# Twenty-five thirds of the 5x5 taps placed in and behind the front of the next image, a second layer norm three strips deep, and the routing matmuls ahead of two convolution taps

**Profile.** The page is one execution under the profiler, slowest core; times in us unless marked ns, Lnnn a source line. Parts: engine busy times, 40 slices in busy tenths (PEclk is TensorE's granted clock), DMA queues, the critical chain, the costliest instruction groups (busy, mean ns, idle before and its releaser), DMA issues. The chain is left out here.

```text
span 11255.5 us, 195330 instructions
## 1 busy us (share of the span) xinstructions
PE 8691.5 (77%) x61658; PEld 3730.4 (33%) x61658; DVE 9132.4 (81%) x11355; ACT 5942.0 (53%) x10997; POOL 6006.6 (53%) x3646
## 2 busy tenths in 40 slices
PE   5888888888888888778777878777777777777750
PEld 3444444444444444422222222222222222222210
DVE  6667666666666666589999999999999999999974
ACT  4555444545454545455555555555555555555542
POOL 2222222222222222178787787887878878787860
PEclk9999999999999999888988888898888988888875
DMA  2222222222222222111111111111111111111129
GB/s 63 64 64 64 64 62 61 63 62 62 62 63 62 63 62 64 47 36 39 33 36 38 32 39 33 36 39 31 39 33 37 37 33 39 33 37 38 32 64 233
DMA packets 865727, 590.60 MB, mean 52 GB/s; under 512 B 622705, under 2 KB 725105, under 8 KB 860497
## 3 DMA queue, kind: packets, MB, share of 16 engines
q1 hardware_dynamic: 761424, 423.61, 16.6%
q0 software_dynamic: 49152, 100.76, 2.5%
q10 hardware_dynamic: 54016, 51.91, 1.6%
HBM read 109.27 MB, written 103.81 MB: 19 GB/s over the span
## 5 line engine op out<-in xcount | busy, mean ns | idle before, releaser
L1079 POOL TENSOR_TENSOR b_hh<-b_hh,b_cn 128x1024 f32<-128x1024 f32 x1600 | 3831.8, 2411 | 1043.3 <-DVE b_hh L1334 1042.0
L1334 DVE TENSOR_TENSOR_SCAN b_hh<-b_dA,b_ub 128x512 f32<-128x512 f32 x3200 | 3870.6, 1210 | 0.0
L231 POOL DMA_DIRECT2D kvsel<-kv x1536 | 1103.0, 721 | 3443.2 <-issue 2619.4
L1203 ACT ACTIVATE b_dA<-b_db,b_negA 128x448 f32<-128x448 f32 x3200 | 1976.9, 633 | 1745.8 <-PE b_db L1428 1737.9
L1326 DVE TENSOR_TENSOR b_ub<-b_ub,b_bn 128x512 f32<-128x512 f32 x3200 | 2177.6, 681 | 367.7 <-PE b_ub L1428 350.9
L1428 PE MATMUL b_ub<-b_rows,b_pick 96*64 96x512 bf16 x6400 | 1405.7, 441 | 995.9 <-DVE b_hh L1334 954.9
L1428 PE MATMUL b_db<-b_rows,b_pick 96*64 96x512 bf16 x6400 | 1270.1, 420 | 218.6 <-ACT b_dA L1203 215.1
L1428 PEld LDWEIGHTS b_ub<-b_rows,b_pick 96*64 96x64 bf16 x6400 | 360.1, 110 | 3179.3 <-DVE b_hh L1334 2521.7
L341 ACT ACTIVATE prob<-score,nmax 128x256 f32<-128x256 f32 (+1 forms) x1600 | 735.6, 471 | 917.2 <-DVE nmax L447 834.4
L475 DVE SCALAR_TENSOR_TENSOR oacc<-vpad,vec,oacc 128x1064 f32<-128x1064 f32 x921 | 1152.3, 1295 | 0.0
L1464 PE MATMUL b_acc<-b_hh,b_gather 64*32 64x512 f32 x12800 | 1045.3, 716 | 3.4 <-POOL b_hh L1079 3.4
(11 more groups left out here) (175 smaller groups left out, 12141.7 us busy)
## 6 DMA issues: line engine op xcount, KB each, us to landing
b_rows<-b_term SPq DMA_DIRECT2D x2400, 64.0 KB, 2.0
kvsel<-kv SPq DMA_DIRECT2D x1600, 64.0 KB, 2.0
kvsel<-kv POOLq DMA_DIRECT2D x1536, 64.0 KB, 2.0
xpad<-in_x SPq DMA_DIRECT2D x18, 1568.0 KB, 10.6
ys<-ysb ACTq DMA_DIRECT2D x16, 1600.0 KB, 10.0
b_yc<-ys SPq DMA_DIRECT2D x100, 256.0 KB, 2.7
xr<-b_xo SPq DMA_DIRECT2D x100, 256.0 KB, 2.1
x<-x3pad SPq DMA_DIRECT2D x16, 1568.0 KB, 18.1
```

Source lines behind the costliest of these rows:

```text
L231: eng.dma_start(kvsel[:, slot, j, :, WPIX * t:WPIX * (t + 1)].unsqueeze(1), kv[:, bass.ds(at[t], 1), :, :]).then_inc((s_kv, s_kg)[j][slot] ...
L1079: nc.gpsimd.tensor_tensor(out=now, in0=now, in1=cn[:, par, :].unsqueeze(1).broadcast_to([C, 2, HT]), op=ALU.mult).then_inc(s_pm, 1)
L1203: nc.scalar.activation(later(dA[:, k % DEEP, :]), later(db[k % 2][:, :]), ACT.Exp, scale=negA[:, 8 * q + e:8 * q + e + 1]).then_inc(s_a, 1)
L1334: nc.vector.tensor_tensor_scan(hh[:, k // 2 % PDEEP, HT * (k % 2):HT * (k % 2 + 1)], dA[:, k % DEEP, :], ub[(UNITS * par + k) % 3][:, :], ...
```

**Starting point.**

| | us |
|---|---|
| median of 3 runs | 11258.98 |
| lowest and highest | 11227.84, 11259.8 |
| the profiled execution | 11257.59 |
| its span in the profile | 11255.5 |
| busy in the span: VectorE (DVE) | 9132.4 (81%) |
| TensorE matmul (PE) | 8691.5 (77%) |
| GpSimd (POOL) | 6006.6 (53%) |
| ScalarE (ACT) | 5942.0 (53%) |

**Reference program.**

```python
x = x + _dwconv(x, pos_w, pos_b)                       # 3x3, per channel
xh = x.transpose(0, 2, 3, 1)
y = _ln(xh, ln1_g, ln1_b)
qkv = y @ qkv_w + qkv_b
...
logits = jnp.einsum('bpc,bqc->bpq', q_win * SCALE, k_win)   # 49 windows of 8x8 pixels
_, idx = jax.lax.top_k(logits, TOPK)                        # TOPK = 4
...
att = jnp.einsum('bpqhd,bpkhd->bphqk', q_pix * SCALE, k_sel)
att = jax.nn.softmax(att, axis=-1)
o = jnp.einsum('bphqk,bpkhd->bpqhd', att, v_sel).reshape(B, P2, W2, C)
...
lepe = _dwconv(v_img, lepe_w, lepe_b)                  # 5x5, per channel: 25 taps
o = (o + lepe) @ wo_w + wo_b
xh = xh + o
z = _ln(xh, ln2_g, ln2_b)
z = jax.nn.gelu(z @ mlp_w1 + mlp_b1, approximate=False) @ mlp_w2 + mlp_b2
xh = xh + z
```

**Modification.**

- The 60 thirds get an explicit order (`ORDER`), in which a third may come as soon as the strips of values that it reads are written. Five follow strip 3 of the front, five strip 4, five strip 5 and two strip 6; eight come behind the search for the top four. The 35 others stand beside 24 of the pairs, one or two to a pair. A third now waits for the third of the same rows one tap before it, wherever that stands in the order; before, the three thirds of a tap took turns.
- The second layer norm has three buffers for the centred strip, its squares and the scale, and two for the variance and its logarithm. ScalarE squares strip s + 2 behind the scale of strip s, and TensorE's list is `var(s)`, `project(s + 3)`, `cen(s + 2)`. It takes two more PSUM banks that the MLP uses, so the first hidden matmuls wait for their release.
- The means of the windows come ahead of two convolution matmuls that stood before them. Two stay between means and logits.

```diff
--- before.py
+++ after.py
@@ -67,16 +67,41 @@
         upper = [ctx.enter_context(nc.psum_tensor(f"upper{i}", [C, 512], FP32)) for i in range(2)]
 
 
+
         PTAP = 5
         VTAP = LEPE_TAPS - PTAP
         CUTS = (0, 19, 38, H)
         THIRDS = len(CUTS) - 1
         LEPES = VTAP * THIRDS
-        EARLY, EACH = 4 * THIRDS, 2
+        SLOTTED, EARLY = {3: 5, 4: 5, 5: 5, 6: 2}, 25
+        PACE = (LEPES - EARLY) / 24
+
+        def values_for(part):
+
+            return min(-(-(CUTS[part + 1] + 2) // WS), H // WS)
+
+        def order():
+
+            left = [0] * THIRDS
+            out = []
+
+            def take(n, strips):
+                for _ in range(n):
+                    part = min((x for x in range(THIRDS) if values_for(x) <= strips and left[x] < VTAP),
+                               key=lambda x: (left[x], x))
+                    out.append((left[part], part))
+                    left[part] += 1
+
+            for s in sorted(SLOTTED):
+                take(SLOTTED[s], s)
+            take(LEPES - len(out), H // WS)
+            return out
+
+        ORDER = order()
 
         def taken(p):
 
-            return min(EARLY + EACH * (p + 1), LEPES)
+            return min(EARLY + int(PACE * (p + 1) + 0.999), LEPES)
 
         bank = [score[:, i] for i in range(HEADS)]
         bank += [turn[:, HEADS * i:HEADS * (i + 1)].rearrange("c j m -> c (j m)") for i in range(2)]
@@ -108,9 +133,9 @@
         x3pad = sb("x3pad", [C, H + 2, W + 2])
         ysb = sb("ysb", [C, SPX])
 
-        sq = sb("sq", [C, 2, STRIP])
-        lnv = sb("lnv", [C, STRIP])
-        rstd = sb("rstd", [C, 2, STRIP])
+        sq = sb("sq", [C, 3, STRIP])
+        lnv = sb("lnv", [C, 2, STRIP])
+        rstd = sb("rstd", [C, 3, STRIP])
         xn = sb("xn", [C, 2, NWIN, WPIX])
         xw = sb("xw", [C, P2])
         qw = sb("qw", [C, 2, P2])
@@ -181,6 +206,17 @@
             at = _V[name][0] + i
             return vec[rows, at:at + n]
 
+
+
+        def deep(second):
+            return 3 if second else 2
+
+        def centred(s, second):
+            return bank[(0, 1, 5)[s % 3] if second else s % 2][:, 0:STRIP]
+
+        def spread(s, second):
+            return bank[(2, 3)[s % 2] if second else 2][:, 0:STRIP]
+
         SN = NWIN
         PAIRS = (P2 + 1) // 2
 
@@ -318,18 +354,24 @@
             nc.scalar.activation(fbq[:, :], fb[:, 0:1], ACT.Copy, scale=SCALE).then_inc(s_fb, 1)
             act.wait_ge(s_fb, ONE + 2)
 
+            def square(b, s, second):
+                act.wait_ge(s_cen, ONE + b * 2 * SN + s + SN * second + 1)
+                nc.scalar.activation(sq[:, s % deep(second)], centred(s, second), ACT.Square).then_inc(s_sq, 1)
+
+            def scale(b, s, second):
+
+                n = b * 2 * SN + s + SN * second + 1
+                act.wait_ge(s_var, ONE + n)
+                nc.scalar.activation(lnv[:, s % 2], spread(s, second), ACT.Ln, bias=epsc[:, 0:1]).then_inc(s_ln, 1)
+                act.wait_ge(s_ln, ONE + n)
+
+                if s >= deep(second):
+                    act.wait_ge(s_xn2 if second else s_xn, ONE + b * SN + s - deep(second) + 1)
+                nc.scalar.activation(rstd[:, s % deep(second)], lnv[:, s % 2], ACT.Exp, scale=-0.5).then_inc(s_rs, 1)
+
             def norm(b, s, second):
-
-                n = b * 2 * SN + s + SN * second + 1
-                act.wait_ge(s_cen, ONE + n)
-                nc.scalar.activation(sq[:, s % 2], bank[s % 2][:, 0:STRIP], ACT.Square).then_inc(s_sq, 1)
-                act.wait_ge(s_var, ONE + n)
-                nc.scalar.activation(lnv[:, :], bank[2][:, 0:STRIP], ACT.Ln, bias=epsc[:, 0:1]).then_inc(s_ln, 1)
-                act.wait_ge(s_ln, ONE + n)
-
-                if s >= 2:
-                    act.wait_ge(s_xn2 if second else s_xn, b * SN + s - 1)
-                nc.scalar.activation(rstd[:, s % 2], lnv[:, :], ACT.Exp, scale=-0.5).then_inc(s_rs, 1)
+                square(b, s, second)
+                scale(b, s, second)
 
             def weights(b, p):
 
@@ -399,8 +441,12 @@
                             weights(b, p)
                         if p >= 1:
                             turned(b, p - 1)
+                    square(b, 0, 1)
+                    square(b, 1, 1)
                     for s in range(SN):
-                        norm(b, s, 1)
+                        scale(b, s, 1)
+                        if s + 2 < SN:
+                            square(b, s + 2, 1)
                     for s in range(SN):
                         for j in range(MLP):
                             act.wait_ge(s_h, ONE + b * MLP * SN + s * MLP + j + 1)
@@ -461,15 +507,16 @@
 
             def lepe(b, m, p=None):
 
-                k, part = divmod(m, THIRDS)
+                k, part = ORDER[m]
                 lo, up = CUTS[part], CUTS[part + 1]
                 src = vpad[:, k // 5 + lo:k // 5 + up, k % 5:k % 5 + W]
                 if k == 0:
                     dve.wait_ge(s_wo, ONE + b * SN)
+                    dve.wait_ge(s_v, ONE + SN * b + values_for(part))
                     nc.vector.tensor_scalar(out=oacc[:, lo:up, :], in0=src, scalar1=v("lepe_w"), scalar2=obias[:, 0:1],
                                             op0=ALU.mult, op1=ALU.add).then_inc(s_lepe, 1)
                 else:
-                    dve.wait_ge(s_lepe, ONE + b * LEPES + m - THIRDS + 1)
+                    dve.wait_ge(s_lepe, ONE + b * LEPES + ORDER.index((k - 1, part)) + 1)
                     if p is not None:
                         dve.wait_ge(s_oa, ONE + b * MERGES + merged(p))
                     nc.vector.scalar_tensor_tensor(out=oacc[:, lo:up, :], in0=src, scalar=v("lepe_w", k),
@@ -539,15 +586,16 @@
 
             def front(b):
 
+                done = 0
                 for s in range(SN):
                     normalise(b, s)
                     sums(b, s)
                     if s >= 1:
                         image_of_values(b, s - 1)
+                    for _ in range(SLOTTED.get(s, 0)):
+                        lepe(b, done)
+                        done += 1
                 image_of_values(b, SN - 1)
-                dve.wait_ge(s_v, ONE + SN * (b + 1))
-                for m in range(THIRDS):
-                    lepe(b, m)
                 dve.wait_ge(s_lg, ONE + b + 1)
                 nc.vector.tensor_copy(lg[:, :], bank[0][0:P2, 128:128 + P2]).then_inc(s_top, 1)
                 dve.wait_ge(s_top, ONE + 3 * b + 1)
@@ -557,7 +605,7 @@
                 dve.wait_ge(s_ix, ONE + 16 * b)
                 dve.sem_inc(s_gate, 1)
                 nc.vector.max_index(out=ix8[:, :], in_max=mx8[:, :], in_values=lg[:, :]).then_inc(s_top, 1)
-                for m in range(THIRDS, EARLY):
+                for m in range(done, EARLY):
                     lepe(b, m)
 
             for n in range(POS_TAPS):
@@ -594,12 +642,13 @@
 
                     residual(0)
                     residual(1)
+                    residual(2)
                     for s in range(SN):
-                        if s + 2 < SN:
-                            residual(s + 2)
+                        if s + 3 < SN:
+                            residual(s + 3)
                         dve.wait_ge(s_rs, ONE + b * 2 * SN + SN + s + 1)
                         nc.vector.tensor_tensor(out=xn2[:, NWIN * s:NWIN * (s + 1), :].rearrange("c w k -> c (w k)"),
-                                                in0=bank[s % 2][:, 0:STRIP], in1=rstd[:, s % 2], op=ALU.mult
+                                                in0=centred(s, True), in1=rstd[:, s % 3], op=ALU.mult
                                                 ).then_inc(s_xn2, 1)
                     positions(b + 1, 0)
                     for s in range(SN):
@@ -629,20 +678,23 @@
             def cen(b, s, second):
                 if second:
                     pe.wait_ge(s_x2, ONE + b * SN + s + 1)
-                    if s >= 2:
-                        pe.wait_ge(s_xn2, ONE + b * SN + s - 1)
+                    if s >= 3:
+                        pe.wait_ge(s_xn2, ONE + b * SN + s - 2)
                     x = x3pad[:, 1 + WS * s:1 + WS * (s + 1), 1:W + 1]
                 else:
                     if s >= 2:
                         pe.wait_ge(s_xn, ONE + b * SN + s - 1)
                     x = x1[:, WS * s:WS * (s + 1), :]
-                nc.tensor.matmul(bank[s % 2][:, 0:STRIP], centre[:, :], x, start=True, stop=True).then_inc(s_cen, 1)
+                nc.tensor.matmul(centred(s, second), centre[:, :], x, start=True, stop=True).then_inc(s_cen, 1)
 
             def var(b, s, second):
                 n = b * 2 * SN + SN * second + s
                 pe.wait_ge(s_sq, ONE + n + 1)
-                pe.wait_ge(s_ln, ONE + n)
-                nc.tensor.matmul(bank[2][:, 0:STRIP], mean[:, :], sq[:, s % 2], start=True, stop=True
+                if second and s >= 1:
+                    pe.wait_ge(s_ln, ONE + n - 1)
+                else:
+                    pe.wait_ge(s_ln, ONE + n)
```

(20 more changed lines are left out.)

**Effect.**

| | before | after |
|---|---|---|
| median, us | 11255.17 (4 runs) | 10998.16 (4 runs) |
| lowest and highest | 11227.84, 11259.8 | 10976.78, 11007.17 |
| the profiled execution, span | 11255.5 | 10974.7 |

A forecast was written before the change was run, and what follows sets the result against it. VectorE was taken to bound the pairs and latency the second layer norm; 6 + 9.3 + 2 less 0.3 gave 17 us an image, 272 in all: 10987 us, predicted as 10990, range 10900 to 11090.

The forecast's parts named there:

- the second layer norm: Second layer norm of the image stage: three deep, a strip falls from 3.92 to 2.25 us, 9.3 us gained.
- The pairs: Pairs of the image stage: 13 thirds leave, a pair takes 5.2 us instead of 5.44, about 6 us an image.
- The thirds in the front: Front of the image stage: 17 thirds fall into idle time, costing at worst a few tenths of a us.
- the earlier search: Front: means two convolution matmuls earlier bring top four, gathers and first scores about 2 us earlier an image.
- The strongest way to slower: Beside the pairs: denser TensorE work lowers its clock from 0.93, a pair takes 6.1 us, 11320 us; slower 0.02.

**Why the prediction was right in its sum and wrong in one term.**

**The main cause is the second layer norm.** It was forecast to fall from 3.92 to 2.25 us a strip with three buffers, because it was bound by the latency of a chain over the engines and not by work. The trace shows 2.25 us, with TensorE busy 20.16 of 20.45 us. The norm's stretch went from 29.40 to 18.48 us, 10.9 us an image against 9.3 forecast: the last two strips, with no projection left, followed in 1.7 and 1.2 us. With the second layer norm alone put back, the kernel took 11172 us against 10998, so 167 us (by the ratios; 174 by the medians) of the 257 hang on it.

**Half of that is the order of a queue; the other half came with the third buffer.** With two buffers but the variance queued ahead of the next centring, the kernel took 11082 us. Before the change the centring of strip s + 1 waited for its buffer at the head of TensorE's list, and a variance that had its data stood behind it: in the strip looked at it started 1.2 us after its squares were ready. The Trainium skill, PSUM — Partial Sum Buffer, section Engine vs sequencer instructions, says that matmuls start and complete in program order; the trace agrees, since in the norm before, in each of the six strips that had a next one to centre, the variance started right behind that centring, never ahead of it. With two buffers in the new order a strip takes 3.16 us, as the squares wait for a centring behind a projection. Whether two buffers with that centring ahead of the projection would have given more was not run, so it is not shown that the other half needs the third buffer.

**The pairs gave what was forecast.** VectorE set them, and 13 thirds of 1.23 us left, 16 us of work. The prediction took 6 us for them, because a pair with one third runs into the loop from the largest over the exponentials and the share to the next largest. The stretch fell from 128.46 to 121.92 us, 6.5 us. The loop was tested by leaving out 11 further thirds, 13.5 us of work an image: the time fell by 70 us, 4.4 us an image, and half of the pairs still took 4.86 us or more. With the thirds put back as before the loss was 48 to 59 us by the times and 81 us in the trace, where 90 had been expected. By the traces norm and thirds make up the whole gain (191 and 81 us of 269); by the times 24 to 42 us of the 257 are left to neither, within the 52 us by which runs of one kernel differ.

**The thirds in the front are almost free.** Five needed 6.76 us in the trace where 6.75 us had been idle, each waiting for the one before: a strip grew by 0.1 us at most. The prediction had allowed a few tenths of a us for all.

**The missed step is the earlier search.** The prediction said that the means of the windows come two convolution matmuls earlier, that the top four, gathers and first scores would so come 2 us earlier, and that the pairs would start so much earlier. Counted from the front's first sums, the copy of the logits came 2.03 us earlier (57.52 to 55.49), but the first scores only 0.2 us (69.1 to 68.9) and the first exponential 0.8 us later: the stretch from the logits to it grew by 2.79 us. The term is worth -0.8 us, not +2. Two things stand between.

The scores also wait for ScalarE to copy the last strip of the convolution. Before the change a gather was what the first scores waited for last, in all 15 images; after it, that copy was, in all 15. It ends 68.3 us behind the first sums before and 68.5 after, since the convolution matmuls only changed their order and two strips of the front grew by 0.1 us. And ScalarE's first exponential came 5.3 us behind the issue of its store before the change and 5.8 us after it, in an idle time that no semaphore ends. The start of one image's pairs in the kernel before:

```profile
1273.64 0.39 ACTq L424 DMA_DIRECT2D ys<-ysb  x1
1274.16 0.69 PE L706 MATMUL score<-kvsel,qs 32*64 32x256 f32 x16 [2.34 <-DMA kvsel<-kv]
...
1280.31 0.47 ACT L341 ACTIVATE prob<-score,nmax 128x256 f32<-128x256 f32 x1 [6.91 <-issue]
```

With the means put back behind two convolution matmuls, the logits came 1.5 us later, the first exponential did not move (74.6 us behind the first sums in both), and the time was the same (ratio 0.9753 against 0.9769, intervals overlapping). Nor was it the means alone that moved the logits: with the thirds put back as before, three of them ahead of the copy of the logits, that copy came at 57.38 us. The error hid in the reading of the kernel before: its search was followed down the chain of gathers and scores to the largest, but not on to ScalarE, which had 6.9 us of idle put down to "issue" right there.

**What holds ScalarE there is the jump of its loop and, as far as the traces show, a fetch of instructions.** Its sequencer's records have the idle time between the compare-and-branch at the end of the loop over images and the first instruction at its head, in all 15 turns: 3.7 to 5.7 us before the change, 3.4 to 5.8 after it. A transfer on an instruction queue starts 1.9 to 4.3 us behind the branch in all 30 turns, and ScalarE goes on 1.3 to 1.7 us after that start. With all but a fifth of the store issued earlier the idle time fell from 5.0 to 3.9 us in the mean but stayed, and the record behind the issue of a store came within 0.04 us, so the issue is not what holds ScalarE. The first image, which it enters without the jump, has its exponential 0.03 us behind the end of the largest. The Trainium skill, Runtime: NRT & Kernel Launch, section Instruction fetch mechanics, says that a taken branch whose target is outside the two pages held makes the engine wait for a DMA of the target page; the trace agrees in the place of the idle time and in the transfer that precedes its end. It was not tried to take the jump away, and the trace does not name the engine that a transfer serves, so the fetch is well supported and not proved.

The sum, 6 + 9.3 + 2 - 0.3 = 17 us an image, met the measured 16.8 us because the norm's 1.6 us and the pairs' 0.5 us above forecast paid for most of the search's 2.8 us below it. The time was 8 us from the forecast 10990.

**No loss to the clock, perhaps a gain.** The strongest way to slower was a lower granted clock beside the pairs. It rose: over the pairs of all 16 images it was 0.94 in the mean against 0.90 before (1.00 in one stretch of 19 pairs, 0.93 in the 22 before), and 0.897 against 0.890 over the span. With the thirds put back beside the pairs it was 0.90 again. Some of the pairs' 6.5 us can thus be the clock's; no run separates the two. The norm owes it nothing: in the image looked at its clock was 1.00 before and 0.92 after.

**What to carry to other kernels.**

When a chain of short steps over three engines has one engine waiting most of the time, look first at what stands at the head of each in-order list: half of the norm's gain here, a third of the whole, came from one changed order and needed no memory. Work moved out of a loop is worth only the stretch down to the next loop of latency, here about 0.4 us for each 1.23 us third. Before an earlier result is booked as a gain, follow its consumers on every engine up to the last one that has to be ready; one of them may be late for its own reasons.

**What was not expected of the hardware.**

ScalarE stands still for 3.4 to 5.8 us at each turn of its loop over images, right behind the branch, and an instruction transfer starts only 1.9 to 4.3 us into that time, among the data transfers. The idle time is longest with the DMA engines full: in the changed kernel they were busy 0.90 to 0.95 in the four turns of under 4 us, and 0.98 or more in the eleven longer ones. The first exponential so comes 3.7 us (mean of 15) behind the end of the largest that it needs, against 0.03 us in the first image; that is 55 us over the 15 turns at most, and no busy row or semaphore wait of the page shows it, only an idle time put down to "issue".
